# A gather of one graph of each pair from two rounded halves, and the moves on four engines that go with it

## What was changed

Graph 1 of each pair is gathered from halves (`gather_halves`), graph 0 still whole. ScalarE rounds the masked exponentials of graph 1 (`mask_hi`, into the buffers of `x1h` and `x1l` that the pair leaves free) and writes the high half of the messages in its Relu; VectorE makes both low halves (`mask_lo`, into the buffer of `sig_h` once `conv2` is done with it, and `message_lo`). On VectorE the second `scale_in` moves ahead of the second `combine_mixed`. On GpSimd the power of the second degrees and the self loops are interleaved with the powers of the second norm. On TensorE the transposes of the next pair's first graph move from the front of gate z to within it.

```diff
+        msg_h, msg_l = (sb(name, [P, NB, D], FP32R) for name in ("msg_h", "msg_l"))
...
+        em_l = sig_h[:].rearrange("p s k i -> p (s k i)")[:, 0:NB * N].rearrange("p (b n) -> p b n", b=NB)
+        def em_h(par):
+            return x1h_pair[1 - par], x1l_pair[1 - par]
...
             # tensor
+            def gather_halves(pair, par):
+                pe.wait_ge(eml_ok, pair + 1)
+                pe.wait_ge(msgl_ok, pair + 1)
+                for b in range(NB):
+                    mm = split3(bank(GATHER_BANK[1]), msg_h[:, b, :], msg_l[:, b, :], (em_h(par)[b // 2][:, b % 2, :], em_l[:, b, :]),
+                                b == 0, b == NB - 1)
+                mm.then_inc(nm_mm, 1)
...
-                gather(pair, 1)
+                gather_halves(pair, par)
...
                 gate_n_hidden(pair, par, 0, first)
-                if not last:
-                    transpose_x1(pair + 1, 0)
-                gate(pair, par, 0, GATE_Z, first)
+                gate(pair, par, 0, GATE_Z, first, None if last else lambda: transpose_x1(pair + 1, 0))
...
             # scalar
-                nc.scalar.activation(msg[:, s, :, 0:D], msg[:, s, :, 0:D], ACT.Relu).then_inc(msg_ok, 1)
+                nc.scalar.activation(msg_h[:] if s == 1 else msg[:, 0, :, 0:D], msg[:, s, :, 0:D], ACT.Relu).then_inc(msg_ok, 1)
+            def mask_hi(pair, par, first):
+                act.wait_ge(em_ok, after(pair, 1))
+                if not first:
+                    act.wait_ge(in_mm, after(pair - 1, 1))
+                for h in range(2):
+                    i = nc.scalar.activation(em_h(par)[h][:], em[1][:, 2 * h:2 * h + 2, :], ACT.Copy)
+                i.then_inc(emh_ok, 1)
...
                 message_out(pair, 1)
+                if first:
+                    mask_hi(0, 0, True)
                 if not last:
                     degree(pair + 1, 1)
+                if not first:
+                    mask_hi(pair, par, False)
...
             # vector
+            def mask_lo(pair, par):
+                dve.wait_ge(emh_ok, pair + 1)
+                dve.wait_ge(c2_mm, of_pair(pair, 4, 5))
+                for h in range(2):
+                    i = nc.vector.tensor_tensor(em_l[:, 2 * h:2 * h + 2, :], em[1][:, 2 * h:2 * h + 2, :], em_h(par)[h][:].bitcast(FP32), ALU.subtract)
+                i.then_inc(eml_ok, 1)
+            def message_lo(pair):
+                dve.wait_ge(msg_ok, after(pair, 1))
+                nc.vector.scalar_tensor_tensor(msg_l[:], msg[:, 1, :, 0:D], 0.0, msg_h[:].bitcast(FP32), ALU.max, ALU.subtract).then_inc(msgl_ok, 1)
...
                 if first:
                     weights_lo(CONV2_WEIGHTS, GATE_WEIGHTS)
+                elif not last:
+                    scale_in(pair + 1, 1)
                 combine_mixed(pair, 1)
-                if not last:
-                    scale_in(pair + 1, 1)
+                if first:
+                    scale_in(1, 1)
+                message_lo(pair)
+                mask_lo(pair, par)
                 xc_lo(pair, 0)
...
             # gpsimd
-                if not first:
+                if first:
+                    add_self_loops(1, 0)
+                    degrees(1, 1)
+                    add_self_loops(1, 1)
+                else:
                     second_rsqrt(pair - 1, 0)
+                    if not last:
+                        degrees(pair + 1, 1)
+                        add_self_loops(pair + 1, 0)
                     second_rsqrt(pair - 1, 1)
-                if not last:
-                    add_self_loops(pair + 1, 0)
-                    degrees(pair + 1, 1)
-                    add_self_loops(pair + 1, 1)
+                    if not last:
+                        add_self_loops(pair + 1, 1)
+                if not last:
                     first_rsqrt(pair + 1, 0)
```

More of the change, by code:

```diff
@@ L208, in gnn_kernel @@
             "b2h_ok nearh_ok farh_ok mixedh_ok b2l_ok nearl_ok farl_ok mixedl_ok").split())
-        square_ok, rows_hi, rows_lo, rows_dup, rows_ok, rows_mm, dR_ok, dL_ok, dist_mm, exp_ok, em_ok, nm_mm, nmh_ok, nml_ok = (sem(x) for x in (
-            "square_ok rows_hi rows_lo rows_dup rows_ok rows_mm dR_ok dL_ok dist_mm exp_ok em_ok nm_mm nmh_ok nml_ok").split())
+        square_ok, rows_hi, rows_lo, rows_dup, rows_ok, rows_mm, dR_ok, dL_ok, dist_mm, exp_ok, em_ok, emh_ok, eml_ok, msgl_ok, nm_mm, nmh_ok, nml_ok = (sem(x) for x in (
+            "square_ok rows_hi rows_lo rows_dup rows_ok rows_mm dR_ok dL_ok dist_mm exp_ok em_ok emh_ok eml_ok msgl_ok nm_mm nmh_ok nml_ok").split())
         c2_mm, b2_out_ok, gc_step, xch_ok, xcl_ok = (sem(x) for x in "c2_mm b2_out_ok gc_step xch_ok xcl_ok".split())
```

## What the kernel has to compute

```python
# layer 0: a graph convolution, then residual and layer norm
a = adj + eye(512);  d = a.sum(-1) ** -0.5
x = layernorm(x + relu((d[:, None] * a * d[None, :]) @ x @ W.T + b))
# layer 1
h      = relu(bn1(conv1(x.T)));  h = bn2(conv2_17_taps(h))
x_conv = relu(h + x.T).T
s      = x @ w_se.T + b_se                         # 3 numbers a node
A      = exp(-|s_n - s_m|^2) * adj                 # 512 x 512
msg    = relu(x @ w_msg.T + b_msg)
x_nmp  = A @ msg                                   # "the gather"
r, z   = sigmoid gates, n = tanh gate, of [x_conv, x_nmp] and x
x      = layernorm(x + (1 - z) * n + z * x)
```

## Baseline

| quantity | before |
|---|---|
| time, median of 3 (lowest to highest) | 435.04 us (434.76 to 436.61) |
| the profiled execution: time, span | 435.29 us, 433.5 us |
| mean granted clock of TensorE | 0.998 |
| PE busy | 418.1 us, 96% of the span |
| PEld busy | 323.4 us, 75% |
| DVE busy | 353.3 us, 82% |
| ACT busy | 265.6 us, 61% |
| POOL busy | 145.3 us, 34% |
| PE's share of the chain that ended last | 86% |

### Profiler output for the unedited kernel

How to read it: one execution, slowest core, us unless ns; L and a number is a source line. 1 busy time by engine, 2 the same in 40 slices (tenths; PEclk the granted TensorE clock), 3 DMA queues, 4 the chain that set the end, 5 groups by cost and what they waited for, 6 DMA issues and landing times.

```text
span 433.5 us, 7032 instructions
## 1 busy us (share of the span) xinstructions
PE 418.1 (96%) x2333; PEld 323.4 (75%) x2333; DVE 353.3 (82%) x894; ACT 265.6 (61%) x538; POOL 145.3 (34%) x160
## 2 busy tenths in 40 slices
PE   7989989999999999999999999999999999999993
PEld 5858737897488956898478975899578984889673
DVE  2488977899679986899689987899878996799845
ACT  3278744765576845776556755768457746666434
POOL 1260142326142171424432271323523252421313
PEclk9999999999999999999999999999999999999999
DMA  8950544016330446107350255305361173000011
GB/s 298 355 174 2 192 124 147 25 57 235 103 119 25 151 141 192 52 1 240 105 166 24 98 194 135 110 2 192 119 183 41 14 273 87 17 2 2 2 50 48
DMA packets 42789, 48.71 MB, mean 112 GB/s; under 512 B 1664, under 2 KB 25856, under 8 KB 42624
## 3 DMA queue, kind: packets, MB, share of 16 engines
q1 hardware_dynamic: 42752, 48.25, 34.4%
HBM read 44.05 MB, written 4.19 MB: 111 GB/s over the span
## 4 chain that ended last, share of the span: by engine, by line
PE 86%; DVE 4%; DMA 3%; ACT 3%; POOL 1%; SPq 1%; issue 1%; DVEq 0%; ACTq 0%; POOLq 0%
PE ps L348 17%; PE ps L349 16%; PE ps L350 16%; PE ps L485 12%; PE ps L377 10%; PE ps L425 3%; PE ps L383 3%; DMA xT<-in_xT 2%; PE ps L561 2%; PE ps L405 2%; PE ps L478 1%; PE ps L435 1%; PE ps L367 1%; DMA adjT<-in_adjT 1%; DVE em L1036 1%; ACT w2h L669 1%
## 5 line engine op out<-in xcount | busy, mean ns | idle before, releaser
L1313 POOL TENSOR_TENSOR rstd<-rstd,neg_half 128x4 f32<-128x4 f32 x32 | 50.8, 1586 | 135.4 <-DVE rstd L907 133.4
L348 PE MATMUL ps<-sig_h,w2h 128*128 128x256 f32 x320 | 92.9, 290 | 0.8 <-issue 0.8
L349 PE MATMUL ps<-sig_l,w2h 128*128 128x256 f32 x320 | 90.8, 284 | 0.0
L350 PE MATMUL ps<-sig_h,w2l 128*128 128x256 f32 x320 | 90.7, 283 | 0.0
L348 PEld LDWEIGHTS ps<-sig_h,w2h 128*128 128x128 f32 x320 | 60.6, 189 | 4.3 <-issue 2.8
L349 PEld LDWEIGHTS ps<-sig_l,w2h 128*128 128x128 f32 x320 | 60.4, 189 | 0.3
L350 PEld LDWEIGHTS ps<-sig_h,w2l 128*128 128x128 f32 x320 | 60.4, 189 | 0.0
L485 PE MATMUL ps<-em,msg 128*128 128x512 f32 x128 | 57.4, 592 | 0.0
L377 PE MATMUL ps<-adjT,yd 128*128 128x512 f32 x112 | 49.6, 594 | 2.2 <-POOL adjT L1321 2.2
L1360 POOL TENSOR_TENSOR gate_tiles<-gate_tiles,x1T 128x512 f32<-128x512 f32 x16 | 23.8, 1490 | 61.8 <-DVE gate_tiles L1099 56.7
L377 PEld LDWEIGHTS ps<-adjT,yd 128*128 128x128 f32 x112 | 20.7, 189 | 30.0 <-issue 22.5
(11 more groups left out here) (168 smaller groups left out, 966.1 us busy)
## 6 DMA issues: line engine op xcount, KB each, us to landing
adjT<-in_adjT SPq DMA_DIRECT2D x15, 1024.0 KB, 5.5
adjN<-in_adjN SPq DMA_DIRECT2D x14, 1024.0 KB, 5.8
adjT<-in_adjT SPq DMA_DIRECT2D x18, 256.0 KB, 3.7
xN<-in_xN SPq DMA_DIRECT2D x16, 256.0 KB, 2.8
out<-mixed SPq DMA_DIRECT2D x15, 256.0 KB, 2.6
em<-in_w2T SPq DMA_DIRECT2D x1, 1088.0 KB, 10.5
adjN<-in_adjN SPq DMA_DIRECT2D x2, 512.0 KB, 3.9
gate_tiles<-in_staged SPq DMA_DIRECT2D x1, 576.0 KB, 10.1
```

The costliest lines, as they stand in the source:

```text
L348: nc.tensor.matmul(o, wh, parts[0], start=start, stop=False)
L349: nc.tensor.matmul(o, wh, parts[1], start=False, stop=False)
L350: return nc.tensor.matmul(o, wl, parts[0], start=False, stop=stop)
L1313: nc.gpsimd.tensor_tensor(out_, src, neg_half[:, 0:out_.shape[1]], ALU.pow).then_inc(done, 1)
```

## Forecast, written ahead of the run

The prediction took TensorE's matmul chain to bound the kernel. Seven pairs gaining 0.3 us (2.1 us) plus 0.64 us in the last gave about 2.7 us: 435.0 - 2.7 = 432.3 us, range 429.9 to 434.8.

## Timing with the edit

Change in run time: +1.1%.

The change makes the kernel slower: 440.67 us (median of 13 runs, 436.83 to 441.96) against 435.04 us (13 runs, 434.23 to 436.61). The ratio is 1.0113, with a 95% interval of 1.0093 to 1.0133.

What follows compares the result with a forecast made beforehand.

Steps and rivals of the forecast that it cites:

- off the path in every pair: Added work: VectorE some 2.9 us a pair, ScalarE about 2 us, claimed to fit into their waiting without delaying TensorE.
- a gain of 0.3 us: Each of seven pairs: TensorE gains only 0.3 us, since the second conv1 follows x1's low half, which hangs on ScalarE.
- a gain of 0.64 us: Last pair: without a next pair, it was to keep the shorter gather's whole 0.64 us.
- ScalarE's two roundings, about 2 us, fall into 4.9 us of waiting: ScalarE, each pair: the added roundings, about 2 us, were to fit into 4.9 us of idle time.
- The shorter product: TensorE's gather of graph 1: 12 matmuls from halves, 2.80 us instead of 3.44, so 0.64 us less a pair.
- forecast 224.2: ScalarE in a middle pair: copy of x1T starts at 224.2 on the old scale instead of 223.43, 0.76 us later.
- forecast 225.2: ScalarE in a middle pair: tanh of gate z at 225.2 against 225.51 before, after two copies of 0.49 us pitch.
- its total of 2.7 us: Whole kernel: 2.1 us from seven pairs plus 0.64 us from the last, about 2.7 us off 435.0.
- the strongest way to the other side: VectorE's new low half holds up GpSimd's second self loops; TensorE waits about 1 us in each of seven pairs: 439 us.

## Afterwards

### Why the prediction was wrong

The prediction was 432.3 us; the kernel took 440.67 us. The sign was wrong, and the step that failed is the one that called the added work of ScalarE and VectorE off the path in every pair, from the timeline of one middle pair. The sum then gave pair 0 a gain of 0.3 us, where the rounding's place cost 5.6 us, and the last pair a gain of 0.64 us, where its gather from halves cost 3.3 us.

**The main cause.** Two new waits of TensorE, 3.6 us in pair 0 and 2.1 us in the last pair, and a half clock that went with both, cost 440.67 - 432.44 = 8.2 us. With both causes removed, the last pair gathered whole and the gather from halves kept in the other seven, the kernel took 432.44 us, 0.9933 (0.9912 to 0.9955) of the time before.

**Pair 0: where the rounding stands.** "ScalarE's two roundings, about 2 us, fall into 4.9 us of waiting" is true of the middle pairs. In pair 0 the diff puts the rounding ahead of the next degrees. It waits there for the mask, which ends at 54.25, and lasts 2.0 us, so the degrees start at 56.19 instead of 52.48 and the gate weights' high halves at 58.64 instead of 54.95. VectorE waits 3.87 us for those, and the aggregate needs the `yd` behind them. With this one call moved behind the weights the kernel took 435.09 us: 5.6 us less.

**The last pair: nothing stands between the two gathers.** In the middle pairs two aggregates and a product, 7.8 us of TensorE, lie between the gather of graph 0 and that of graph 1, and cover the low halves. The last pair has no next pair. There the gather from halves follows at once, and VectorE ends the low halves 2.09 us later. With the last pair gathered whole the kernel took 437.36 us: 3.3 us less. The prediction counted a gain of 0.64 us for this pair, which it took to be free of limits just because nothing of a next pair ran in it.

**The clock: a term that the sum did not have.** Behind the wait of 3.6 us the granted clock was 0.50 from 64 to 68 us, and an aggregate that took 3.70 us before took 6.37. Behind the wait of 2.09 us it was 0.57 from 414 to 418 us. At a clock of 0.50 TensorE runs at the lower of its two levels, 1.2 GHz instead of 2.4. With spare matmuls in both waits, and the work behind them starting as late as in the change, the kernel took 437.2 us: 3.5 us of the loss were the clock. The one run of the change with a mean granted clock of 0.998 took 436.83 us, near that. The other 440.67 - 3.5 - 432.44 = 4.7 us are the waits themselves, less the last gather's own gain: by the traces 3.62 us less the old wait of 0.71, plus 2.09, less 0.64, or 4.4 us. The Trainium skill, "TensorE: Matmul & The Clock Gate", Part 1, says that the throttled clock is the default and that activity releases it; by that rule idleness and not load brings the clock down, and the filled run agrees (0.996 to 0.999 granted, against 0.986 to 0.998 in the runs of the change).

**What was right: the gain of a middle pair.** The shorter product gives 0.62 us (2.82 instead of 3.44), and a pair keeps 0.35 us of it, forecast as 0.3. The rest goes where the prediction put it: the transposes sit inside gate z, the copies of x1T push the tanh of that gate, the low half of x1 for the second `conv1` comes from the same queue of ScalarE, and TensorE waits for it. With the start of the pair's first gather as zero (204.64 before, 209.29 after, so 4.65 us apart), the copy of x1T starts at 224.19 on the scale of before, forecast 224.2, the tanh at 225.16, forecast 225.2, and the low half is 0.34 us earlier (229.87 against 230.21). With both ends mended the kernel took 2.6 us less than before; its seven pairs gathered from halves give 7 x 0.35 = 2.45 us of that, where the prediction had 2.1 for them. That its total of 2.7 us is so near to 2.6 is in part luck, since 0.64 us of it stood for the last pair, which this kernel gathers whole.

**What was feared and did not come.** What the prediction named as the strongest way to the other side was VectorE holding up GpSimd's second self loop, with a wait of TensorE in seven pairs and a time of 439 us. The time is near that, but not for that reason. The exclusion is there (the low half of the messages took 1.77 us beside the self loop and 0.69 us without it), but it was GpSimd that had begun first and VectorE that waited, and no wait of TensorE in the middle pairs follows from it. The Trainium skill, "SBUF — State Buffer", section "Who interferes with whom", has a lock on a pair of ports shared by the two engines, for VectorE's instructions with two inputs in SBUF; the rows agree.

### What to carry to other kernels

A loop over stages that overlap has three kinds of passes: the first, the middle and the last. Slack read in the middle says nothing of the first, where the order of a queue can be another, or of the last, where the work that covered the addition is missing; check each new dependence in all three. And a new wait of TensorE costs more than its length when the clock falls with it: here two waits of 5.7 us in sum brought 3.5 us more, which matmuls without purpose won back.

### What the runs showed of the hardware

- In the last pair a wait of 2.09 us, behind a gather of 3.6 us at full clock, was followed by matmuls 0.43 us apart instead of 0.23. The granted clock was still 1.00 from 412 to 414 us, though the wait ended at 413.62: it fell behind the wait. In pair 0 it fell within the wait of 3.62 us, which ended at 64.13 (0.69 from 62 to 64 us).
- A wait of about the same length need not bring the clock down: near the start of the program TensorE waited 2.0 us for another `yd`, and the granted clock was 1.00 throughout the first 50 us.
- The fall differs from run to run: the change took from 436.83 us, at a mean granted clock of 0.998, to 441.96 us, at 0.987. With the last pair whole, the aggregate behind the same 3.6 us wait took 5.18 us in the profiled execution, and in the change 6.37.
